# Attention with a feed-forward on one core: minima joined once per group, heads turned by VectorE before they are stored

**Trace summary.** How to read it: one execution, slowest core, us unless ns; L and a number is a source line. 1 busy time by engine, 2 the same in 40 slices (tenths; PEclk the granted TensorE clock), 3 DMA queues, 4 the chain that set the end, 5 groups by cost and what they waited for, 6 DMA issues and landing times.

```text
span 2383.0 us, 50764 instructions
## 1 busy us (share of the span) xinstructions
PE 2264.9 (95%) x19024; PEld 1649.7 (69%) x19024; DVE 1856.9 (78%) x2862; ACT 1534.5 (64%) x2746; POOL 1211.2 (51%) x1095
## 2 busy tenths in 40 slices
PE   8999999986999999999999999999999999989995
PEld 6888878862666666666666666666666666767774
DVE  5444433348999788899999999999999999646666
ACT  4333323334888777788888888888888888832221
POOL 1000001103776877777777777777777777820000
PEclk9999999997999999999999999999999999989997
DMA  7554335442212222222212122322122121163220
GB/s 256 159 185 143 122 103 171 145 135 50 53 44 78 53 56 67 53 53 64 57 44 73 44 57 45 72 49 53 48 70 54 48 57 28 33 197 97 88 85 30
DMA packets 254024, 197.80 MB, mean 83 GB/s; under 512 B 46516, under 2 KB 224852, under 8 KB 253812
## 3 DMA queue, kind: packets, MB, share of 16 engines
q1 hardware_dynamic: 243204, 157.58, 23.8%
q0 software_dynamic: 10608, 37.37, 5.2%
HBM read 128.68 MB, written 66.22 MB: 82 GB/s over the span
## 4 chain that ended last, share of the span: by engine, by line
PE 38%; DVE 10%; ACT 6%; issue 5%; POOL 1%; DMA 1%; another core or an unknown queue 0%; DVEq 0%; POOLq 0%; ACTq 0%; SPq 0%
PE out_acc L893 14%; PE scores_t L878 13%; PE attn_acc L1517 5%; PE lead_scores L866 4%; DVE scores_below L1006 3%; ACT probs L921 2%; DVE piece_mins L986 2%; ACT probs_t L930 2%; POOL probs_t L776 1%; DVE values_lo L1020 1%; PE heads_t_psum L1460 1%; DVE work L1393 1%; DVE row_shift L995 1%; ACT values_hi L953 0%; PE gate_up_psum L1489 0%
## 5 line engine op out<-in xcount | busy, mean ns | idle before, releaser
L776 POOL TENSOR_TENSOR probs_t<-probs,probs_t 128x512 f16<-128x512 f32 (+1 forms) x960 | 1108.3, 1163 | 392.6 <-ACT probs_t L930 374.2
L921 ACT ACTIVATE probs<-scores_below,score_scales 128x512 f32<-128x512 f32 (+1 forms) x960 | 686.2, 715 | 270.0 <-DVE scores_below L1006 232.9
L893 PE MATMUL out_acc<-values_hi,probs_t 128*128 128x129 f16 (+1 forms) x7680 | 809.5, 220 | 14.0 <-issue 7.9
L893 PEld LDWEIGHTS out_acc<-values_hi,probs_t 128*128 128x128 f16 (+1 forms) x7680 | 624.2, 97 | 132.7 <-issue 9.9
L893 PE MATMUL out_acc<-values_lo,probs_t 128*128 128x128 f16 (+1 forms) x3840 | 702.6, 218 | 0.0
L1006 DVE TENSOR_TENSOR scores_below<-scores_t,row_shifts_all 128x512 f32<-128x512 f32 (+1 forms) x960 | 648.0, 676 | 39.2 <-PE scores_t L878 24.6
L986 DVE TENSOR_REDUCE piece_mins<-lead_scores 128x1 f32<-128x1024 f32 (+1 forms) x512 | 569.5, 1114 | 53.6 <-PE lead_scores L866 46.7
L930 ACT ACTIVATE probs_t<-probs 128x512 f16<-128x512 f32 (+1 forms) x960 | 589.5, 614 | 0.0
L893 PEld LDWEIGHTS out_acc<-values_lo,probs_t 128*128 128x128 f16 (+1 forms) x3840 | 378.0, 98 | 109.6 <-issue 0.6
L878 PE MATMUL scores_t<-queries_pair,keys_pair 128*128 128x512 f16 (+1 forms) x1440 | 392.6, 382 | 9.6 <-DVE scores_below L1006 9.2
L878 PE MATMUL scores_t<-queries_pair_more,keys_pair 128*128 128x512 f16 (+1 forms) x1440 | 389.6, 379 | 8.2 <-DVE scores_below L1006 7.0
(11 more groups left out here) (172 smaller groups left out, 2091.0 us busy)
## 6 DMA issues: line engine op xcount, KB each, us to landing
queries_scratch<-q_rows SPq DMA_DIRECT2D x32, 512.0 KB, 3.0
row_shifts_all<-row_shift_scratch SPq DMA_DIRECT2D x64, 256.0 KB, 5.3
heads_scratch<-out_rows SPq DMA_DIRECT2D x64, 256.0 KB, 5.4
raw_area<-heads_scratch SPq DMA_DIRECT2D x64, 256.0 KB, 2.8
fresh_area<-keys_scratch SPq DMA_DIRECT2D x16, 929.0 KB, 7.2
values_scratch<-kv_slots SPq DMA_DIRECT2D x56, 256.0 KB
fresh_area<-values_scratch SPq DMA_DIRECT2D x16, 896.0 KB
keys_scratch<-kv_slots SPq DMA_DIRECT2D x48, 256.0 KB
```

Source lines behind the costliest of these rows:

```text
L776: nc.gpsimd.tensor_tensor(pt[0:n, g % 2, c, LO, :], pe_[0:n, m % ERING, :], pt[0:n, g % 2, c, HI, :], ALU.subtract).then_inc(lo_done, 1)
L893: last = nc.tensor.matmul(oacc[:, n % 2, 0:cols], pt[0:r, g % 2, c, p, u * P:(u + 1) * P], rhs[0:r, j % 2, c, 0:cols], start=c == 0 and te ...
L921: nc.scalar.activation(pe_[0:n, m % ERING, :], dt[0:n, m % DRING, :], ACT.Exp, scale=sh.score_scale[0:n, B + b:B + b + 1]).then_inc(e_done, 1)
```

**Starting point.**

| what | value |
|---|---|
| median of 3 runs | 2386.09 us |
| the profiled execution | 2384.77 us, span 2383.0 us |
| TensorE (PE) busy, whole span | 2264.9 us, 95% |
| VectorE (DVE) busy | 1856.9 us, 78% |
| ScalarE (ACT) busy | 1534.5 us, 64% |
| GpSimd (POOL) busy | 1211.2 us, 51% |
| 1000 to 1500 us (steady attention) | PE 495.89, DVE 484.22, ACT 425.00, POOL 370.75 us; DMA share 0.22 |
| 2200 to 2300 us (output stage) | PE 95.36, DVE 65.95, ACT 24.38, POOL 7.21 us; DMA share 0.31 |
| granted TensorE clock, mean of the execution | 0.981 |
| store of a group's heads, issue to landing | 5.4 us, 256 KB |

**Computes.**

```python
def attention(latents, context):              # latents = layernorm(x), context = ctx
    hidden = concatenate([context, latents], axis=1)             # 1857 keys a batch
    q = (latents @ Wq).reshape(4, 256, 4, 8, 128)                # 32 heads on 4 key heads
    k = (hidden @ Wk).reshape(4, 1857, 4, 128)
    v = (hidden @ Wv).reshape(4, 1857, 4, 128)
    scores = einsum('bqhgd,bkhd->bhgqk', q, k) / sqrt(128)
    attn = softmax(scores, axis=-1)
    out = einsum('bhgqk,bkhd->bqhgd', attn, v)
    return out.reshape(4, 256, 4096) @ Wo
x = x + attention(layernorm(x), ctx)
x = x + feed_forward(layernorm(x))   # gate, up, silu, down; rows quantized to 8 bits on the way
```

**Modification.** In `attend` the minima of a group's four units are kept side by side, and two operations on 4 columns join them, once per group. After the four units of a group are scaled, one VectorE transpose turns every 32x32 square of its 128x512 rows; four stores, one for each 32 partitions, put the squares where a full turn has them, in runs of 32 numbers. Queries 2 and 3 are loaded ahead of the first values and of the next keys. In `output` the rows are loaded already turned, and ScalarE and VectorE split them out of SBUF instead of PSUM; the raw half is free for the next load when the low part is made. The identity is now made as bf16, and some small scratch tiles get places of their own.

```diff
+SQUARE = 32
+O_PARTS = 16 * (P // SQUARE)
...
 # attend, sync
             def spread_shifts(g):
-                sp.wait_ge(m_done, UNITS * (g + 1))
+                sp.wait_ge(m_done, g + 1)
...
             def store_o(g):
-                sp.wait_ge(o_taken, UNITS * (g + 1))
-                sp.dma_start(o_scr[g].rearrange("u p d -> p u d"), ob[:, g % 2]).then_inc(o_st[g % 2], 16)
+                sp.wait_ge(o_turned, g + 1)
+                for i in range(P // SQUARE):
+                    sp.dma_start(o_scr[g].rearrange("(j d) (u i q) -> i d u j q", d=SQUARE, u=UNITS, q=SQUARE)[i],
+                                 obt[i * SQUARE:(i + 1) * SQUARE, g % 2].rearrange("d (u j q) -> d u j q", u=UNITS, q=SQUARE)).then_inc(o_st[g % 2], 16)
             load_q(1)
             sp.wait_ge(pad_zero, 1)
+            load_q(2)
+            load_q(3)
             load_v(0)
             load_k(1)
             for i in range(-LEAD, GROUPS + 1):
-                if 1 < i + 3 < GROUPS:
+                if 3 < i + 3 < GROUPS:
                     load_q(i + 3)
...
 # attend, scalar: take_out
                 if u == 0:
-                    wait(act, o_st[g % 2], 16 * (g // 2))
+                    wait(act, o_turned, g - 1)
...
 # attend, vector
-            def row_shift(n):
-                g, u, b = n // UNITS, n % UNITS, n // (UNITS * HEAD * KVH)
-                dve.wait_ge(amin_done, n + 1)
-                dve.wait_ge(bmin_done, n + 1)
-                if u == 0:
-                    wait(dve, m_st[g % 2], 16 * (g // 2))
-                nc.vector.scalar_tensor_tensor(out=mrow[:, g % 2, u:u + 1], in0=mins[:, n % 2, 0:1], scalar=mins[:, n % 2, 1:2], in1=lift[:, b:b + 1],
-                                               op0=ALU.min, op1=ALU.add).then_inc(m_done, 1)
+            def row_shifts(g):
+                b = g // (HEAD * KVH)
+                dve.wait_ge(amin_done, UNITS * (g + 1))
+                dve.wait_ge(bmin_done, UNITS * (g + 1))
+                nc.vector.tensor_tensor(least_all[:], mins[:, g % 2, 0], mins[:, g % 2, 1], ALU.min).then_inc(least_done, 1)
+                dve.wait_ge(least_done, g + 1)
+                wait(dve, m_st[g % 2], 16 * (g // 2))
+                nc.vector.tensor_tensor(mrow[:, g % 2], least_all[:], lift[:, b], ALU.add).then_inc(m_done, 1)
...
+            def turn_out(g):
+                dve.wait_ge(o_taken, UNITS * (g + 1))
+                wait(dve, o_st[g % 2], O_PARTS * (g // 2))
+                nc.vector.transpose(obt[:, g % 2], ob[:, g % 2].rearrange("p u d -> p (u d)")).then_inc(o_turned, 1)
...
                 for k in range(4):
                     m = chunk(i, u, k)
+                    if u == 1 and k == 1 and i >= 2:
+                        turn_out(i - 2)
                     if k == 3:
-                        if ahead is not None:
-                            row_shift(ahead)
+                        if ahead is not None and u == UNITS - 1:
+                            row_shifts(i + LEAD)
...
             factor(ALL - 1)
+            turn_out(GROUPS - 1)
...
 # output, sync: load_o
-                held(ot_done, PIECES * b + (r - 1))
-                sp.dma_start(oraw[:, r % 2, :].rearrange("p (u d) -> p u d", u=UNITS),
-                             o_scr[bass.ds(PIECES * b + r, 1), :, :, :].rearrange("o u p d -> p (o u) d")).then_inc(o_ld[r % 2], 16)
+                held(o_lo, PIECES * b + (r - 1))
+                sp.dma_start(oraw[:, r % 2, :], o_scr[bass.ds(PIECES * b + r, 1), :, :].rearrange("o p n -> (o p) n")).then_inc(o_ld[r % 2], 16)
...
 # output, scalar
             def hi_of_heads(b, r):
-                act.wait_ge(ot_done, PIECES * b + (r + 1))
+                act.wait_ge(o_ld[r % 2], 128 * b + 16 * (r // 2 + 1))
                 wait(act, piece_done, PIECES * b + (r + 1 - OS))
-                nc.scalar.activation(os_[:, r % OS, HI, :], ot[:, r % 2, :], ACT.Copy).then_inc(o_hi, 1)
+                nc.scalar.activation(os_[:, r % OS, HI, :], oraw[:, r % 2, :], ACT.Copy).then_inc(o_hi, 1)
+            for par in range(2):
+                act.wait_ge(sh.o_st[par], O_PARTS * (GROUPS // 2))
...
 # output, vector: lo_of_heads
-                nc.vector.tensor_tensor(os_[:, r % OS, LO, :], ot[:, r % 2, :], os_[:, r % OS, HI, :].bitcast(F32), ALU.subtract).then_inc(o_lo, 1)
+                nc.vector.tensor_tensor(os_[:, r % OS, LO, :], oraw[:, r % 2, :], os_[:, r % OS, HI, :].bitcast(F32), ALU.subtract).then_inc(o_lo, 1)
...
 # output, tensor
-            def transpose_heads(b, r):
-                pe.wait_ge(o_ld[r % 2], 128 * b + 16 * (r // 2 + 1))
-                wait(pe, o_lo, PIECES * b + (r - 1))
-                for u in range(UNITS):
-                    last = nc.tensor.transpose(ot[:, r % 2, u * P:(u + 1) * P], oraw[:, r % 2, u * P:(u + 1) * P], ident32[:])
-                last.then_inc(ot_done, 1)
-            for r in range(AHEAD):
-                transpose_heads(0, r)
...
-                    if r in splits:
-                        transpose_heads(*splits[r])
                     pe.wait_ge(o_lo, PIECES * b + (r + 1))
```

More of the change, by code:

```diff
@@ L697, in attend @@
         ob = sb("out_rows", [P, 2, UNITS, D], F32)
-        mins = sb("piece_mins", [P, 2, 2], F32)
+        obt = sb("out_rows_turned", [P, 2, UNITS * D], F32)
+        mins = sb("piece_mins", [P, 2, 2, UNITS], F32)
+        least_all = sb("lead_mins", [P, UNITS], F32)
         mrow = sb("row_shift", [P, 2, UNITS], F32)
-        lift = sb("shift_lift", [P, B], F32)
+        lift = sb("shift_lift", [P, B, UNITS], F32)
         rk = sb("row_factor", [P, 4], F32)
@@ L711, in attend @@
         a_done, b_done, amin_done, bmin_done = (sem(s) for s in ("lead_a_done", "lead_b_done", "min_a_done", "min_b_done"))
-        m_done = sem("row_shift_done")
+        least_done, m_done = sem("lead_min_done"), sem("row_shift_done")
         m_st = [sem(f"row_shift_stored{p}") for p in range(2)]
@@ L715, in attend @@
         st_done, ev_done, e_done, hi_done, lo_done = (sem(s) for s in ("scores_t_done", "scores_shifted", "exp_done", "chunk_hi", "chunk_lo"))
-        pv_done, rk_done, o_taken = sem("pv_done"), sem("rk_done"), sem("o_taken")
+        pv_done, rk_done, o_taken, o_turned = sem("pv_done"), sem("rk_done"), sem("o_taken"), sem("o_turned")
         o_st = sh.o_st
@@ L848, in _ @@
             for g in range(2):
-                sp.dma_start(sh.raw[:, g * HID:(g + 1) * HID].rearrange("p (u d) -> p u d", u=UNITS), o_scr[g].rearrange("u p d -> p u d")).then_inc(sh.o_ld[g], 16)
+                sp.dma_start(sh.raw[:, g * HID:(g + 1) * HID], o_scr[g]).then_inc(sh.o_ld[g], 16)
             store_o(GROUPS - 1)
@@ L985, in least @@
                 dve.wait_ge((a_done, b_done)[piece], n + 1)
-                nc.vector.tensor_reduce(mins[:, n % 2, piece:piece + 1], sa[:, piece, 0:(ACOLS, BCOLS)[piece]], AX.X, ALU.min).then_inc((amin_done, bmin_done)[piece], 1)
-            def row_shift(n):
-                g, u, b = n // UNITS, n % UNITS, n // (UNITS * HEAD * KVH)
-                dve.wait_ge(amin_done, n + 1)
-                dve.wait_ge(bmin_done, n + 1)
-                if u == 0:
-                    wait(dve, m_st[g % 2], 16 * (g // 2))
-                nc.vector.scalar_tensor_tensor(out=mrow[:, g % 2, u:u + 1], in0=mins[:, n % 2, 0:1], scalar=mins[:, n % 2, 1:2], in1=lift[:, b:b + 1],
-                                               op0=ALU.min, op1=ALU.add).then_inc(m_done, 1)
+                nc.vector.tensor_reduce(mins[:, n // UNITS % 2, piece, n % UNITS:n % UNITS + 1], sa[:, piece, 0:(ACOLS, BCOLS)[piece]], AX.X, ALU.min).then_inc((amin_done, bmin_done)[piece], 1)
+            def row_shifts(g):
[6 more added lines that the diff above has]
+                nc.vector.tensor_tensor(mrow[:, g % 2], least_all[:], lift[:, b], ALU.add).then_inc(m_done, 1)
             def shifted(m):
@@ L1045, in _ @@
             dve.wait_ge(sh.scales_done, 3)
-            nc.vector.reciprocal(lift[:], sh.score_scale[:, 0:B]).then_inc(lift_done, 1)
+            nc.vector.reciprocal(lift[:, :, 0], sh.score_scale[:, 0:B]).then_inc(lift_done, 1)
             dve.wait_ge(lift_done, 1)
-            nc.vector.tensor_scalar(lift[:], lift[:], float(np.log(HEADROOM)), None, ALU.mult).then_inc(lift_done, 1)
+            nc.vector.tensor_scalar(lift[:, :, 0], lift[:, :, 0], float(np.log(HEADROOM)), None, ALU.mult).then_inc(lift_done, 1)
             dve.wait_ge(lift_done, 2)
+            for u in range(1, UNITS):
+                nc.vector.tensor_copy(lift[:, :, u], lift[:, :, 0]).then_inc(lift_done, 1)
+            dve.wait_ge(lift_done, 1 + UNITS)
             for i in range(-LEAD, GROUPS + 1):
@@ L1088, in output @@
         qit = sb("q_inter_t", [P, FF // P, P], F32R)
-        ident32 = sb("ident_f32", [P, P], F32)
-        ident = ident32[:].bitcast(BF16).rearrange("p (n two) -> p n two", two=2)[:, :, 1]
+        ident = sb("ident_bf16", [P, P], BF16)
         stats = sb("ln2_stats", [P, 2, 6], F32)
@@ L1095, in output @@
```

(36 more changed lines are left out.)

**Outcome.** New time over old: 0.9898, so faster.

The changed kernel takes 2360.86 us (median of 4 runs, 2357.86 to 2364.98) against 2385.24 us before (now the median of 4 runs): a ratio of 0.9898, 95% interval 0.9882 to 0.9915, or 24.4 us less. The profiled span falls from 2383.0 to 2356.3 us.

The account below looks back on a forecast made before the run. The prediction took TensorE, almost never visibly idle, to set the pace, with VectorE nearly as full in the steady attention. Its terms summed as 2386 - 22 - 8 - 10 + 5 = 2351 us, between 2325 and 2372.

Parts of the forecast that it names:

- Output stage: Output stage: without 64 turns of 0.44 us, 28 us leave TensorE, of which 22 us were expected as gain.
- Between the stages: Between attention and output: last heads need a VectorE turn and a store in 128-byte pieces, ScalarE waits; 5 us lost.
- Start of the attention: Attention's start: the one 11.2 us wait for queries should mostly go, as queries 2 and 3 load first; 8 us gained.
- Steady attention: Steady attention: less VectorE work, but TensorE's visible waits for VectorE are only 25.5 us; 10 us gained.
- the forecast 77 to 180 us: Steady attention: VectorE's net work saved, 256 joins removed against 128 small operations and 64 turns added; 77 to 180 us.
- A slower outcome of 2431 us: Attention and output: scattered stores delay shifts and loads, raw heads come free late; about 2431 us, slower given chance 0.05.
- Its second part: Output stage, within the slower outcome: raw heads free only after the low part is made slow the pieces; 16 us.

**Why the prediction was right, and where its terms were not.**

**The outcome held, with another make-up.** Forecast were 2351 us within 2325 to 2372; the time was 2360.86 us, against 2385.24 before. The main cause was named: TensorE no longer turns the heads in the output stage. With four unused turns a piece put back on TensorE the changed kernel took 2377.23 us, 0.9973 of before where it had been at 0.9898: 18 of the 24 us, or 14.7 us of the profiled spans' 26.7. The pieces went from 2.80 back to 3.24 us apart. That the sum came within 10 us is in part luck: the loss of 5 us expected between the stages turned out a gain of 7, and the gain of 10 expected in the steady attention a loss of 7.

**Output stage, 22 us expected: right.** From its first product to the end the stage is 21.0 us shorter (276.8 to 255.8). Of 64 turns of 0.44 us, 28 us or 7.0 a batch, not all arrived, as forecast: the four batches gained 3.9, 7.3, 5.8 and (to the end) 4.1 us. The forecast put what is missing down to VectorE in the batches that carry the feed-forward, but 3.1 of the missing 7 us are missing in the first batch, which has none: there three late steps from one piece to the next took 5.01, 4.24 and 4.38 us, in a stretch where ScalarE waits for the loads of rows, and TensorE's granted clock was 0.66 for 5 us behind a wait of 2.0 us. With the unused turns back, these steps were 3.19, 3.21 and 3.72 us, and the next batch started only 0.5 us later.

**Between the stages, 5 us lost expected: wrong, 7.1 us were gained.** The cost that the step names is real: the last store landed 2.3 us after its issue before, and now it is 4.3 us until ScalarE, which waits for it, goes on. What the step missed is a row of TensorE's waits that it did not use: 7.1 us for the load of heads. In TensorE's order the turn of piece 2, whose load is asked for only after the last store and the turn of piece 0, stood ahead of the products of piece 0. With the turn gone, the first product comes 7.1 us after the attention's last and not 14.1.

By the runs that early start is worth something only together with rows that are split out of SBUF without TensorE. When in the kernel before only the turns of the first batch were moved behind the products, the first product also came at 6.8 us, but the time was 2383.93 against 2382.48 us: TensorE waited 1.91 and 3.13 us for loads of rows inside the batch instead, and the twelve products behind those waits took 4.59 and 5.31 us, not 2.80. In the kernel with unused turns a load of 9.39 us in the same batch cost no step. So besides TensorE's time, the uncoupling of the split from TensorE pays: the output stage of that kernel is 14.6 us shorter than before in one pair of profiles, and by the medians the whole kernel is 6.4 us faster. Which part of it comes from the order at the start in that kernel, and which from the split running ahead, no run separates.

**Start of the attention, 8 us expected: 5.2.** The wait of 11.2 us for queries went, but from 520 to 720 us TensorE's waits for VectorE rose by 4.2 us (14.7 to 18.9). Over all six traces the three kernels that load queries 2 and 3 first end group 0 at 582.9 to 584.0 us, the three others at 588.9 to 590.7, so the gain is 5 to 8 us. The loads of the queries were not tried alone, but the minima alone do not bring it (590.5).

**Steady attention, 10 us gained expected: wrong, 6.6 us lost.** VectorE's work fell by less than the forecast 77 to 180 us: by 36.8 over the whole span, mainly as the low parts of keys and values took longer (below). And two things failed in the step from work to time. First, it took the waits for VectorE as a stock that less work draws down. With the minima joined once per group alone, VectorE was busy 865.98 us of 950 instead of 919.84, and the time was 2382.39 against 2382.48 us. TensorE sets the pace there (942.68 of 950 us busy, at a granted clock of 1.00): groups 20 to 60 gained 0.07 us each, 2.7 us in all, and groups 1 to 19 lost as much. Second, the step named the new turn as a lump in front of a shift and gave it no price of its own. Between the traces of before and after, groups 20 to 59, the only instruction of TensorE's sequence that starts markedly later, by the median, is the one that opens the scores of chunk 8 (0.15 to 0.34 us in three of every four groups) or 9 (0.19 us in the fourth). Chunk 8 needs the shift of chunk 6 done, and the turn of 0.70 us stands one shift ahead of that. With the turn two shifts later, in the place of a former join, and the same work, the kernel took 2351.91 us (0.9877 of before, against 0.9898), and groups 20 to 60 took 957.5 us instead of 964.4: in these groups the place of the turn, not its time, makes the loss. But they hold only 3.0 of the 6.6 us. Nearly all the rest, 3.5 us, was lost in groups 1 to 19, where the kernel with the turn moved loses 2.8 us against before and the one with the minima alone 2.7, while a kernel with the attention of before loses nothing there when it is profiled again. So this half goes with the minima joined once per group, by one trace of each kernel; which wait it is stays open.

**A slower outcome of 2431 us was named, and did not come.** It rested on the scattered stores holding up the loads behind them. The stores of 64 KB landed after 4.0 us (median), and the kernel with the same stores and the turn moved has groups of 23.35 us, 0.10 us below before. The Trainium skill ("DMA: Bandwidth & Descriptors", section "Specifications") says that transfers below 512 bytes do not reach line rate. The trace agrees in part: packets under 512 bytes went from 46,516 to 180,660, and the hardware queue took 25.8% of the 16 engines' time and not 23.8% for the same 157.6 MB, but in the steady attention the DMA share only went from 0.22 to 0.25, and there was room. Its second part, raw rows that come free only after the low part is made, cost little as well: behind the first product TensorE's waits for split rows come to 2.6 us in the whole output stage.

**What to carry to other kernels.**

Read the engine that sets the pace in each stage: taking work off it pays one for one where nothing else ends the waits (0.44 us a piece here), and taking 54 of 920 us off its busy neighbour paid nothing that 12 runs could show. Where a new operation goes into a full neighbour's queue, its place counts as much as its length: put it where an equally long one has gone, and not ahead of the result for which the pacing engine waits next. And look at what an in-order engine has to pass before its first useful work in a new stage; a wait for data that is needed two steps later is in the way of data that is there.

**What the runs showed of the hardware.**

The joins of the minima were slow because of GpSimd, and the wait moved on when they left. GpSimd subtracts to make the low halves of the probabilities, about 1.16 us each. Before, 135 of the 256 joins began while one of these subtractions ran; their median was 1079 ns, and they ended 14 ns (median) after it. Another 100 began shortly before one (28 ns, median) and also ended 14 ns after it, taking 1203 ns (medians). The 21 that met none took 211 ns (median), on a column of one number. After, 34 of the second joins began under a subtraction (median 1026 ns, ending 20 ns after it) and 30 did not (164 ns). The Trainium skill ("SBUF — State Buffer", section "Who interferes with whom") says that a VectorE instruction with two SBUF inputs contends with a GpSimd instruction that reads SBUF, and one with at most one SBUF input does not, outside VectorE's two-port modes; by that rule the joins should wait and the turn should not, and the trace agrees: 64 turns took 693 to 711 ns, 62 of them begun under a subtraction.

With most joins gone, the low parts of keys and values, which come right behind a join's place in the queue and also read two SBUF tiles, rose from 692 and 705 ns (mean) to 1093 and 1031 ns, and to 1079 and 1010 ns when only the joins were changed. The short join ahead of them had been taking the wait on itself. So an operation's mean in the profile can hold a wait that the next one inherits. From 800 to 2000 us the joins fell by 126.8 us (192.9 to 31.4 + 34.7), but the longer low parts took 40.5 of it and the turns 34.8, and 51.5 us were left.

Short waits of TensorE in the output stage could cost more than their length. In the changed kernel a wait of 2.0 us was followed by 5 us in which the granted clock was 0.66 on average, that is, for most of it the lower of its two levels, 1.2 and not 2.4 GHz:

```profile
2145.00:2150.00 5.00, 4.58 (x13) 3.69 (x14) 2.80 (x4) 1.65 (x3) 0.72 (x1) 0.66 0.45 110
```

After the wait of 3.13 us in the kernel with the first turns late it was 0.54 for 6 us, with 20 matrix products where the next 6 us, at 1.00, had 31. Not every wait did this: in the kernel before an idle time of 3.54 us at the same place was followed by 6 us at 1.00. What tells the two apart is not settled here.
